# A position network's first product, contracted over 128 rows in place of 2

## What was changed

The tile `cpb`, which holds both operands of the first product, has 128 rows in place of 2. VectorE's first instruction fills the tile with zeros, ScalarE's queue waits for that before it issues the load, and the load writes rows 0 and 1. The product is written as before and now contracts over 128 rows, 126 of them zero.

```diff
-        cpb = sb("cpb", [2, C + CPB])
+        cpb = sb("cpb", [C, C + CPB])
         cw1, table = cpb[:, 0:C], cpb[:, C:C + CPB]
...
-        dve_own, act_own, pool_own = sem("dve_own"), sem("act_own"), sem("pool_own")
+        dve_own, act_own, pool_own, cpb_dve = sem("dve_own"), sem("act_own"), sem("pool_own"), sem("cpb_dve")
...
             act.dma_start(tiles["early"][:, :], dram["early"]).then_inc(early_in, 16)
-            act.dma_start(cpb[:, :], dram["cpb"]).then_inc(cpb_in, 16)
+            act.wait_ge(cpb_dve, 1)
+            act.dma_start(cpb[0:2, :], dram["cpb"]).then_inc(cpb_in, 16)
             act.dma_start(mask_raw, dram["mask"]).then_inc(mask_in, 16)
...
             own = Chain(dve, dve_own)
+            dve.memset(cpb[:, :], 0.0).then_inc(cpb_dve, 1)
             dve.wait_ge(early_in, 16)
```

## What the kernel has to compute

```python
x = x + _dwconv(x, lpu_w)                      # local 3x3 filter, ahead of q, k, v
qkv = (x @ qkv_w.T)
...
tbl = jax.nn.hard_swish(table @ cpb_w1.T) @ cpb_w2.T     # table (225, 2), cpb_w1 (128, 2), cpb_w2 (16, 128)
bias = tbl[rpi.reshape(-1)].reshape(N, N, nh).transpose(2, 0, 1)
bias = 16.0 * jax.nn.sigmoid(bias)
attn = attn + bias[None]
```

## Baseline

| | |
|---|---|
| time, median of 3 | 169.01 us (168.94 to 169.08) |
| profiled execution: its own time | 170.55 us |
| its span, slowest core (core 7) | 168.7 us |
| spans of the eight cores | 165.4, 167.2, 166.0, 167.2, 165.4, 165.9, 166.0, 168.7 us |
| TensorE matmul busy | 155.4 us, 92% |
| VectorE busy | 128.6 us, 76% |
| ScalarE busy | 101.2 us, 60% |
| GpSimd busy | 26.7 us, 16% |
| VectorE, one 128x512 f32 operation of line 922, mean | 468 ns |

### One profiled run, no edit

One profiled execution on the slowest core, in us unless ns is written; L12 is line 12 of the kernel. 1 busy time (PEld: TensorE's weight loads), 2 busy tenths in 40 slices (PEclk: granted clock), 3 DMA queues, 4 the chain that ended last, 5 costly groups with the idle time before them and its releaser, 6 DMA issues.

```text
span 168.7 us, 3360 instructions; the slowest of 8 cores (165.4 to 168.7 us)
## 1 busy us (share of the span) xinstructions
PE 155.4 (92%) x1324; PEld 98.9 (59%) x1324; DVE 128.6 (76%) x317; ACT 101.2 (60%) x220; POOL 26.7 (16%) x51
## 2 busy tenths in 40 slices
PE   6899927999999997999999999999999997999993
PEld 2576526545679786875556544335455553767772
DVE  1897493399968999985469999199999995532792
ACT  4984414955513334155349999399999994532270
POOL 8594170055000000300000000000000001630000
PEclk9999996999999999999999999999999999999999
DMA  4503993000000000000000000000000000000001
GB/s 97 161 15 128 294 272 117 4 0 4 2 4 0 0 4 0 0 0 0 4 0 2 4 0 0 0 0 6 0 0 4 0 0 0 6 2 0 0 0 62
DMA packets 2163, 5.02 MB, mean 30 GB/s; under 512 B 481, under 2 KB 1187, under 8 KB 2147
## 3 DMA queue, kind: packets, MB, share of 16 engines
q1 hardware_dynamic: 1919, 4.37, 8.9%
q10 hardware_dynamic: 228, 0.43, 0.9%
HBM read 4.48 MB, written 0.32 MB: 28 GB/s over the span
## 4 chain that ended last, share of the span: by engine, by line
PE 71%; DVE 20%; ACT 5%; issue 2%; POOL 0%; DVEq 0%; ACTq 0%; POOLq 0%
PE PB L1266 18%; PE PB L1256 14%; DVE conv L859 6%; PE PB L1043 4%; PE PB L1232 4%; PE PB L1393 3%; DVE x L717 3%; DVE prob L829 2%; PE PB L1298 2%; DVE rnorm L731 2%; PE PB L1434 2%; PE PB L1165 1%; PE PB L1104 1%; PE PB L1442 1%; PE PB L1465 1%
## 5 line engine op out<-in xcount | busy, mean ns | idle before, releaser
L922 DVE TENSOR_SCALAR prob<-t,adder_pack 128x512 f32<-128x512 f32 (+1 forms) x86 | 33.0, 468 | 0.1
L1266 PE MATMUL PB<-products,adder_pack 128*32 128x512 f32 x104 | 30.5, 603 | 0.4 <-ACT products L616 0.4
L1266 PE MATMUL PB<-prob,adder_pack 128*32 128x512 f32 x152 | 30.6, 597 | 0.0
L616 ACT ACTIVATE products<-PB,n3a 128x512 f32<-128x512 f32 x52 | 30.1, 880 | 0.5 <-DVE t L969 0.5
L1256 PE MATMUL PB<-prob,adder_pack 128*32 128x512 f32 (+1 forms) x110 | 20.8, 561 | 0.0
L1256 PE MATMUL PB<-products,adder_pack 128*32 128x512 f32 (+1 forms) x66 | 19.6, 555 | 0.0
L922 DVE TENSOR_SCALAR prob<-t2p,adder_pack 128x512 f32<-128x512 f32 x45 | 17.9, 477 | 0.1
L616 ACT ACTIVATE products<-t2p,n2a 128x512 f32<-128x512 f32 x27 | 16.8, 715 | 1.5 <-issue 1.5
L1232 PE MATMUL PB<-x2p,ffw 128*128 128x256 f32 x72 | 17.4, 382 | 0.0
L1266 PEld LDWEIGHTS PB<-prob,adder_pack 128*32 128x32 f32 x152 | 13.1, 108 | 5.9 <-DVE prob L922 2.5
L1043 PE MATMUL PB<-zeros 128*128 128x512 bf16 x47 | 13.7, 414 | 1.3 <-POOL zeros L394 1.3
(11 more groups left out here) (287 smaller groups left out, 281.0 us busy)
## 6 DMA issues: line engine op xcount, KB each, us to landing
ffw<-in_dw SPq DMA_DIRECT2D x2, 576.0 KB, 6.3
late_pack<-in_late SPq DMA_DIRECT2D x1, 864.0 KB, 10.8
ffn_pack<-in_ffn SPq DMA_DIRECT2D x1, 594.0 KB, 5.7
adder_pack<-in_adder SPq DMA_DIRECT2D x1, 407.5 KB, 9.0
attn_pack<-in_attn SPq DMA_DIRECT2D x1, 386.0 KB, 6.9
products<-in_mask ACTq DMA_DIRECT2D x1, 320.0 KB, 6.5
x_raw<-in_x SPq DMA_DIRECT2D x2, 128.0 KB, 2.7
pos_rows<-postab SPq DMA_DIRECT2D x1, 256.0 KB, 3.4
```

What stands on the lines that cost most here:

```text
L616: act.activation(slot[:, 0:PX] if len(src.shape) == 2 else slot, src, ACT.Abs, bias=bias, scale=0.5).then_inc(unit_act, 1)
L922: dve.tensor_scalar(slot[:, 0:PX] if len(src.shape) == 2 and src.shape[-1] == PX else slot, src, w, None, ALU.max).then_inc(unit_dve, 1)
L1266: ins = mm(PB[P1 * j:P1 * j + P1, 3], sel32[:, P1 - 1 - u % P1:2 * P1 - 1 - u % P1], slot, start=False, stop=False, tile_position=(0, P1 * ...
```

## Expected

It took the start to be bound by TensorE's products and VectorE's chain, which waits for the first position product and then filters image 0. 169.01 us less a 0.95 us gain on late cores gave 168.1 us, range 167.5 to 169.3.

## Timing with the edit

The kernel now needs 0.74% less time.

The changed kernel takes 167.75 us (median of 6 runs), the kernel before it, measured beside it, 168.96 us. The ratio is 0.9926, with a 95% interval of 0.9915 to 0.9936: faster by 0.74%, or 1.2 us.

A forecast was written before the change was run, and what follows sets the result against it.

The forecast's parts named there:

- The padding costs nothing: Kernel start: product streams the same 225 columns; VectorE's fill, about 0.35 us, ends near the load's issue; almost no cost.
- Some cores run the first filter at half pace: Local filter's first group: 3.78 us on core 1, 1.99 us on core 5, read as 1.2 against 2.4 GHz.
- It is the rows: Position product: 1.11 us on 2 rows counts too little as work; with 128 rows TensorE's clock rises by first filter products.
- The late cores set the usual time: Kernel end: 169.01 us less 1.85 us gives 167.16 us, the late cores' span, so they, not core 7, set it.
- The size: the step that was short: Repaired core ends the position product at 6.37 against 6.03 us, 0.34 us later; span about 166.25 us, gain 0.95 us.
- The way to no gain: Kernel start: rows don't matter to the clock, fill delays GpSimd's first fill or load by up to 0.3 us: 169.3 us; slower 0.14.

## Looking back

### Why the prediction was right

The prediction was 168.1 us with a range of 167.5 to 169.3, and the measured 167.75 us lies in it. The main cause of the gain is the one that it named: with 128 rows, work on the position product lets TensorE's clock rise, so that no core does the whole first part of its local filter at half pace. A late core below is one that ended at 167.0 us or later. The range alone says little, since it also held no gain at all (169.01 us); the steps say more.

- **The padding costs nothing.** The prediction put the fill at 0.35 us and beside the path. It took 0.35 us, moved the load's issue by 0.08 us, and with the fill kept and the product cut back to 2 rows the kernel took 169.1 us, the same as before.
- **Some cores run the first filter at half pace.** Before, core 1 needs 3.78 us for the first eight products of the local filter, which core 5 does in 1.99. The nine products of zeros at the beginning start 0.43 us apart for 512 columns each, which is 1.2 GHz, and the filter's factor of 1.9 puts the other at 2.4 GHz. Before the change 68 of 216 cores ended at 167.0 us or later; with it 0 of 40. The Trainium skill (TensorE: Matmul & The Clock Gate, What's actually happening) says that the low rate is the default and that activity releases it; this trace agrees, for every core does its first products of zeros at the low pace. The runs add that with 1.1 us of work on 2 rows behind them a quarter to a third of the cores end late, and those in the profiles stay low until about 10 us (17 of 72 late cores with the zero fill kept, 68 of 216 in the kernel before).
- **It is the rows.** This was an assumption in the prediction, and a rival stood beside it after the result: 128 rows also let weights be loaded early, so that two pauses go. With an extra tiny 2-row product ahead of the 128-row one, which takes the product's early load away again, the kernel took 168.11 us and no core of 64 was late. With 64 rows it took 169.0 us and 12 of 64 cores were late. That leaves the pause ahead of the product out. The other one, about 0.3 us ahead of the filter (its weights loaded at 6.30 us in place of 6.03 us), was in the kernel with 64 rows and not in the one with the tiny product; that it has no part is not shown. Two longer kernels lean to the rows. With the product done three times on 2 rows (174.15 us) two cores were at half pace in the first filter products and five of the six others fell back later; with 128 rows (169.34 and 173.6 us) none was at half pace there and one of eight fell back. Each has one profile, and what makes a core fall is open.
- **The late cores set the usual time.** The prediction subtracted 1.85 us from the timed 169.01 us and found their 167.2 us. In the 27 executions of the kernel before that the later comparisons used, the slowest core ended between 166.7 and 168.8 us, in 22 of them between 167.1 and 167.6 us.
- **The size: the step that was short.** The prediction let the repaired core end its position product at 6.37 us as before, 0.34 us behind core 5, and so reach a span of 166.25 us and a gain of about 0.95 us. It reached 165.9 us: the span gained 1.3 us, the timed kernel 1.2 us. The missing term is the weight load: with the array's full shape kept, the load moved from 5.26 to 4.70 us, under the last product of zeros, and the product then ended at 6.08 us, 0.29 us sooner. With that term taken away the slowest core of the profile ended at 166.3 us and the kernel took 168.11 us. That this is almost the predicted time is partly luck: its ratio to the kernel before is 0.9932 (0.9908 to 0.9956), which cannot be told from the 0.9926 of the change, so the size of the term rests on the traces. The row to look at stood in the trace before: the weight load of the 2-row product began only when the product did, while every product of zeros had its load done ahead. The Trainium skill (TensorEngine Tiling (Array Packing), Key Properties) says that a change of tiling mode drains the engine; the trace agrees, with the product's weights loaded from 5.26 us on 2 rows and from 4.70 us on 128.
- **The way to no gain** (the rows do not matter, the fill delays GpSimd or the load, 169.3 us) did not come: GpSimd's first fill took 0.52 us before and after.

### What to carry to other kernels

Ask of a product that contracts over few rows what it does to its neighbours: here 126 rows of zeros, which cost the product nothing, gave some 0.9 us by the clock (in the profiles, late cores at 167.2 us and none above 166.3 us once the clock rises) and some 0.3 us by a weight load that could go ahead (product end 6.08 in place of 6.37 us). It matters where TensorE's clock has yet to rise and the work behind the product is on the path. In a program on eight cores look at the same line in all of them: the time is that of the unluckiest, and a core that happens to be fast shows nothing of it.

### What the runs showed of the hardware

**The granted clock does not show a start at the low pace.** In the table by stretch (stretch, length, TensorE busy and instructions, granted clock, DMA share, GB/s) core 1 before has, from 5 to 10 us,

```profile
5.00:10.00 5.00, 5.00 (x13) 1.00 0.42 115
```

and core 5

```profile
5.00:10.00 5.00, 4.42 (x25) 1.00 0.35 100
```

Both read 1.00, though core 1 took 3.78 us there for the eight products that core 5 did in 1.99 us. (The counts of 13 and 25 exaggerate this: core 5's hold many products of only 16 columns.) The mean granted clock of a core, 0.990 for both, is no help either. A fall after the rise does show: with the 2-row product done three times, core 3 reads 0.62 from 12 to 16 us, while core 2, at the low pace from the start until nearly 20 us, reads 1.00 all along. At the start of a program the pace has to be read from the durations.

**A load of weights was taken ahead only where the number of rows stayed the same.** Behind the 128-row products of zeros it began at 5.26 us with 2, 32 and 64 rows, on the cores still at the low pace, and at 4.70 us with 128 rows.

**VectorE can be held for the whole of a GpSimd operation.** Core 7 of the profile before, whose clock had risen by 4.7 us, was the slowest, and its loss begins here (its timeline):

```profile
21.31 2.61 POOL L432 TENSOR_TENSOR ffw<-ffw,ffn_pack 128x1152 f32<-128x1152 f32 x1 [1.27 <-DMA ffn_pack<-in_ffn]
21.37 2.62 DVE L731 TENSOR_SCALAR rnorm<-rnorm 128x128 f32<-128x128 f32 x1
```

The same VectorE operation took 0.23 us on the other seven cores, so this one was held for 2.4 us. The rest of its loss fits a fall of TensorE's clock:

```profile
24.14 1.69 PE L1088 MATMUL PB<-rnorm,seltz 128*128 128x128 f32 x8 [3.08 <-DVE rnorm L731]
```

It waited 3.08 us for that result, and from 24 to 30 us its granted clock read 0.72 on this core and 1.00 on the seven others. Running at the same time is not enough for VectorE to be held: on core 0 the GpSimd operation ran from 23.21 to 25.83 us, and VectorE's operations of line 738, which read PB, took 0.41 us beside it, as on core 7 after it. Whether the two meet depends on when `ffn_pack` lands. Of the 27 executions of the kernel before, four had a slowest core of 168.8 us; whether this was the cause in those, too, is not known.
